# Two tiles moved from direct scores to seven-product scores in a one-core attention kernel, with a new start-up order

**Profile.** One profiled execution on the slowest core, in us unless ns is written; L12 is line 12 of the kernel. 1 busy time (PEld: TensorE's weight loads), 2 busy tenths in 40 slices (PEclk: granted clock), 3 DMA queues, 4 the chain that ended last, 5 costly groups with the idle time before them and its releaser, 6 DMA issues. The chain is left out here.

```text
span 712.7 us, 12017 instructions
## 1 busy us (share of the span) xinstructions
PE 687.7 (96%) x3904; PEld 380.8 (53%) x3904; DVE 495.8 (70%) x1008; ACT 431.8 (61%) x665; POOL 149.4 (21%) x157
## 2 busy tenths in 40 slices
PE   5899989999999999999999999999999999999986
PEld 4675545555555555555555555555555555555543
DVE  7967555677776676677676766777667667777753
ACT  6766515756574667656665576657565775666582
POOL 1599980303002030302003030301103030200000
PEclk9999999999999999999999999999999999999999
DMA  9924964989999999999999999989999999997576
GB/s 317 357 94 98 210 173 129 207 222 206 233 221 221 208 226 218 211 220 220 220 234 235 202 213 226 229 206 219 225 210 229 221 214 219 224 201 150 125 173 137
DMA packets 298968, 147.92 MB, mean 208 GB/s; under 512 B 269504, under 2 KB 282560, under 8 KB 298944
## 3 DMA queue, kind: packets, MB, share of 16 engines
q1 hardware_dynamic: 298944, 147.62, 91.9%
HBM read 76.28 MB, written 4.19 MB: 113 GB/s over the span
## 5 line engine op out<-in xcount | busy, mean ns | idle before, releaser
L542 PE MATMUL ps_o<-v_hl,parts_t 128*128 128x512 f16 x1024 | 345.9, 380 | 5.5 <-DMA parts_t<-parts 5.5
L544 PE MATMUL ps_o<-v_hl,parts_t 128*128 128x256 f16 x1024 | 279.3, 273 | 0.0
L1012 DVE TENSOR_TENSOR parts<-prob,parts 128x1024 f16<-128x1024 f32 x128 | 163.5, 1278 | 136.0 <-ACT parts L785 136.0
L542 PEld LDWEIGHTS ps_o<-v_hl,parts_t 128*128 128x128 f16 x1024 | 100.0, 98 | 126.4 <-DMA parts_t<-parts 7.5
L775 ACT ACTIVATE prob<-prob,exp_bias,exp_scale 128x1024 f32<-128x1024 f32 x128 | 158.7, 1240 | 1.1
L785 ACT CAST parts<-prob 128x1024 f16<-128x1024 f32 x128 | 133.9, 1046 | 22.1 <-DMA parts_t<-parts 19.3
L819 ACT COPY ps_s<-ps_s 128x512 f32<-128x512 f32 x56 | 31.9, 570 | 184.5 <-DVE p_max L976 179.7
L976 DVE CUSTOM_DVE_ANT_0 prob<-ps_s,prob,p_max 128x512 f32<-128x512 f32 x154 | 114.9, 747 | 24.8 <-issue 18.5
L544 PEld LDWEIGHTS ps_o<-v_hl,parts_t 128*128 128x128 f16 x1024 | 100.1, 98 | 35.0
L377 POOL TENSOR_TENSOR gf<-gf 128x128 f32<-128x128 f32 x14 | 7.4, 530 | 446.0 <-ACT gf L793 446.0
L483 PE MATMUL ps_s<-ht_hi,ga 128*128 128x512 f16 x168 | 63.9, 380 | 4.0 <-DVE p_max L976 2.1
(11 more groups left out here) (126 smaller groups left out, 806.8 us busy)
## 6 DMA issues: line engine op xcount, KB each, us to landing
prob<-in_adj_dram SPq DMA_DIRECT2D x128, 512.0 KB, 4.6
x_out<-in_x_dram SPq DMA_DIRECT2D x32, 128.0 KB, 4.2
out_dram<-x_out SPq DMA_DIRECT2D x32, 128.0 KB, 4.2
prob<-in_x_dram SPq DMA_DIRECT2D x7, 512.0 KB, 8.0
parts_t<-parts SPq DMA_TRANSPOSE x128, 4.7
prob<-in_x_dram SPq DMA_DIRECT2D x2, 256.0 KB, 2.9
w_in<-in_L_gnn_W_Q_dram SPq DMA_DIRECT2D x1, 256.0 KB, 4.2
w_in<-in_L_gnn_W_K_dram SPq DMA_DIRECT2D x1, 256.0 KB, 4.5
```

What stands on the lines that cost most here:

```text
L542: nc.tensor.matmul(ps_o[:, j % 2, :], parts_t[:, q, 0, col, :], v_hl[:, m, :], start=(m == 0), stop=False)
L544: last = nc.tensor.matmul(ps_o[:, j % 2, 0:D], parts_t[:, q, 1, col, :], v_hl[:, m, 0:D], start=False, stop=(m == TILES - 1))
L1012: nc.vector.tensor_tensor(parts[:, q % 2, 1, :], prob[:, j % ABUFS, q * PAIR:(q + 1) * PAIR], parts[:, q % 2, 0, :], ALU.subtract).then_in ...
```

**Old kernel.**

| What | Value |
|---|---|
| Time, median of three runs (range) | 715.94 us (714.69 to 718.3) |
| The profiled execution: its own time, its span | 714.43 us, 712.7 us |
| TensorE busy, share of the span | 687.7 us, 96% |
| VectorE, ScalarE, GpSimd busy | 495.8, 431.8, 149.4 us |
| TensorE busy in 200 to 240 us, of 40 us | 39.83 us |
| TensorE busy in 0 to 10, 10 to 20, 20 to 30, 30 to 40 us | 3.80, 7.45, 8.96, 8.04 us |
| VectorE busy in the same four stretches | 5.86, 9.48, 9.90, 9.96 us |
| GpSimd busy in 40 to 100 us, of 60 us | 58.64 us |

**Reference program.**

```python
def _L0_gnn_ref(H, A, W_Q, W_K, W_V):      # H: 4096 x 256, A: 4096 x 4096
    scale = 1.0 / jnp.sqrt(jnp.asarray(H.shape[1], dtype=H.dtype))
    HQ = H @ W_Q
    HK = H @ W_K
    scores = jnp.einsum('nd,md->nm', HQ, HK)
    scores = scores * A * scale
    attn = jax.nn.softmax(scores, axis=1)
    return attn @ (H @ W_V)
h = jnp.maximum(_layernorm(x, axis=-1), 0.0)
x = x + _L0_gnn_ref(h, adj, W_Q, W_K, W_V)
```

**Patch.** Tiles 2 and 3 leave the direct form and become a tile pair (the "head", index -1) computed by seven products; only tiles 0 and 1 stay direct (`FIRST = 2`). On TensorE the four blocks of the head follow each other with three `weigh_values` chunks between the starts of two blocks, where the loop has four. Their query sums are made early, by VectorE (`combine_head`). The maximum of the weights is spread over the partitions by a TensorE transpose of a broadcast column and a VectorE reduction, and no `partition_all_reduce` is left; the split of W_V into high and low parts moves from ScalarE and VectorE to GpSimd. GpSimd's scratch for the last two blocks of sums moves from `p5` to a quarter of the adjacency buffer of tile 3, so that the load of that quarter waits until all sums are built. The first x group and W_V load in another order, and the lists of TensorE, ScalarE and VectorE are reordered up to the loop. The loop itself is as before.

```diff
-    FIRST = 4
+    FIRST = 2
+    LOOPED = 4
     PRODUCTS = 7
-    LOOPS = (TILES - FIRST - 4) // UNROLL
+    LOOPS = (TILES - LOOPED - 4) // UNROLL
...
+        w_max_rows = (ps_s[:, 0, BANK:BANK + P], ps_s[:, 0, BANK + P:BANK + 2 * P])
...
-            return lin(i, 2 * PAIRS, PAIRS * n + b)
+            return lin(i, 2 * PAIRS, PAIRS * (n + 1) + b)
+        def is_head(i, n):
+            return isinstance(i, int) and 2 * i + n == -1
...
-            for g in range(GROUPS):
...
             for t in range(2):
                 for q in range(PAIRS):
+                    if t == 1 and q == PAIRS - 1:
+                        sp.wait_ge(t_built, PAIRS)
+                        load_adj(0, 3, q)
                     transpose_pair(0, t, q)
                     load_adj(0, t + ABUFS, q)
...
-            nc.gpsimd.memset(pool_warm[:, 0:1], 0.0).then_inc(pool_ready, 1)
-            pool.wait_ge(pool_ready, 1)
-            nc.gpsimd.partition_all_reduce(pool_warm[:, 1:2], pool_warm[:, 0:1], P, ABSMAX)
-
-            for n in range(2):
-                pool.wait_ge(w_max_ready, n + 1)
-                nc.gpsimd.partition_all_reduce(w_gmax[:, n:n + 1], w_max[:, n:n + 1], P, ABSMAX
-                                               ).then_inc(w_gmax_ready, 1)
+            pool.wait_ge(w_up_ready, 1)
+            nc.gpsimd.tensor_scalar(w_in[:, 0], w_in[:, 0], w_up[:, 0:1], None, ALU.mult).then_inc(wv_scaled, 1)
+            pool.wait_ge(wv_scaled, 1)
+            nc.gpsimd.tensor_copy(wv_hi[:], w_in[:, 0]).then_inc(w_hi_ready, 1)
+            pool.wait_ge(w_hi_ready, 1)
+            nc.gpsimd.tensor_tensor(wv_lo[:], w_in[:, 0], wv_hi[:], ALU.subtract).then_inc(w_lo_ready, 1)
...
-            r1 = p5[:, 0, :]
-            r2 = p5[:, 1, :]
             r3 = b22[:, :]
             for c in range(PAIRS):
+                spare = prob[:, 3, 3 * PAIR:].rearrange("p (k n) -> p k n", k=2) if c >= 2 else p5
+                r1 = spare[:, 0, :]
+                r2 = spare[:, 1, :]
                 step = 15 * c
                 pool.wait_ge(ht_lo_done, 2 * c + 2)
+                if c == 2:
+                    pool.wait_ge(ht_full, GROUPS)
...
+            for n in range((TILES - LOOPED) // 2):
                 step = 5 * n
-                pool.wait_ge(gf_ready, n + 1)
+                pool.wait_ge(gf_ready, n + 2)
...
+            def spread_max(n):
+                pe.wait_ge(w_max_ready, n + 1)
+                nc.tensor.transpose(w_max_rows[n], w_max[:, n:n + 1].to_broadcast([P, P]), ident[:]
+                                    ).then_inc(w_spread, 1)
...
+                head = is_head(i, n)
+                bank = bank_b[1] if head else ps_g[:, 1, :]
                 if isinstance(i, int) and 2 * i + n == 0:
                     pe.wait_ge(g_lo_done, FIRST)
-                else:
-                    pe.wait_ge(gf_ready, lin(i, 2, n))
-                col = (UNROLL * i + FIRST + 2 * n) * P
+                elif not head:
+                    pe.wait_ge(gf_ready, lin(i, 2, n + 1))
...
             def products_1_5(i, n, b):
-                first = isinstance(i, int) and 2 * i + n == 0
+                head = is_head(i, n)
                 if b == 0:
-                    pe.wait_ge(ga_ready, lin(i, 2, n + 1))
-                if first and b == 0:
+                    pe.wait_ge(ga_ready, lin(i, 2, n + 2))
+                if head and b == 0:
                     pe.wait_ge(scaled, PAIRS * FIRST - 1)
                 else:
                     pe.wait_ge(c11_scaled, block_count(i, n, b))
                 product(bank_a, n, A11, *keys(b, 0, 0), True).then_inc(p1_full, 1)
-                if first:
+                if head:
                     pe.wait_ge(t_built, b + 1)
-                if not (first and b == 0):
+                if not (head and b == 0):
                     pe.wait_ge(p5_kept, block_count(i, n, b))
                 product(bank_e, n, S1, *sums(b, 0, 0), True).then_inc(p5_full, 1)
...
             transpose_h(0)
+            spread_max(0)
             weight_product()
             transpose_h(1)
+            spread_max(1)
             pe.wait_ge(w_lo_ready, 1)
             project_v(0)
-            transpose_h(2)
             pe.wait_ge(w_lo_ready, 2)
             g_tile(0, 0, ps_s[:, 0, BANK:PAIR])
+            pe.wait_ge(ht_lo_done, 2)
+            g_pair(0, -1)
+            transpose_h(2)
             project_v(1)
             first_chunk(0)
+            transpose_h(3)
             first_chunk(1)
-            transpose_h(3)
             project_v(2)
+            pe.wait_ge(gf_ready, 1)
             first_chunk(2)
             transpose_h(4)
+            project_v(3)
             first_chunk(3)
             transpose_h(5)
-            project_v(3)
             first_chunk(4)
+            project_v(4)
+            transpose_h(6)
             first_chunk(5)
-            transpose_h(6)
-            project_v(4)
+            project_v(5)
             transpose_h(7)
             first_chunk(6)
-            project_v(5)
+            project_v(6)
             pe.wait_ge(ht_lo_done, GROUPS)
             g_tile(0, 1, ps_g[:, 1, :])
             first_chunk(7)
-            g_tile(0, 2, ps_g[:, 0, :])
-            project_v(6)
             score_chunk(1, 0)
             score_chunk(1, 1)
+            score_chunk(1, 2)
+            score_chunk(1, 3)
+            score_chunk(1, 4)
+            score_chunk(1, 5)
             project_v(7)
-            for s in range(2, LEAD):
-                score_chunk(1, s)
-
-            pe.wait_ge(v_lo_done, GROUPS)
-
             score_chunk(1, 6)
             score_chunk(1, 7)
+            pe.wait_ge(v_lo_done, GROUPS)
+            products_1_5(0, -1, 0)
             weigh_values(0, 0, 0)
-            score_chunk(2, 0)
-            score_chunk(2, 1)
-            g_tile(0, 3, ps_g[:, 1, :])
+            g_pair(0, 0)
+            products_2_6(0, -1, 0)
             weigh_values(0, 0, 1)
-            score_chunk(2, 2)
-            weigh_values(0, 0, 2)
-            score_chunk(2, 3)
-            weigh_values(0, 0, 3)
-            score_chunk(2, 4)
-            score_chunk(2, 5)
-            g_pair(0, 0)
-            weigh_values(0, 0, 4)
-            score_chunk(2, 6)
-            score_chunk(2, 7)
-            weigh_values(0, 0, 5)
-            score_chunk(3, 0)
-            score_chunk(3, 1)
-            weigh_values(0, 0, 6)
-            score_chunk(3, 2)
-            weigh_values(0, 0, 7)
-            score_chunk(3, 3)
-            weigh_values(0, 1, 0)
-            score_chunk(3, 4)
-            score_chunk(3, 5)
-            weigh_values(0, 1, 1)
+            for b in range(PAIRS - 1):
+                s = 2 + 3 * b
+                products_1_5(0, -1, b + 1)
+                weigh_values(0, s // CH, s % CH)
+                products_3_7(0, -1, b)
+                products_2_6(0, -1, b + 1)
+                weigh_values(0, (s + 1) // CH, (s + 1) % CH)
+                product_4(0, -1, b)
+                weigh_values(0, (s + 2) // CH, (s + 2) % CH)
             products_1_5(0, 0, 0)
-            weigh_values(0, 1, 2)
-            score_chunk(3, 6)
             weigh_values(0, 1, 3)
+            products_3_7(0, -1, 3)
             products_2_6(0, 0, 0)
             weigh_values(0, 1, 4)
-            score_chunk(3, 7)
+            product_4(0, -1, 3)
             weigh_values(0, 1, 5)
             def turn(i, v, more):
@@ -695,10 +717,11 @@
                 if b == BPC - 1:
                     last.then_inc(norm_ready, 1)
-            def high_weights(n, raw, hi):
...
+            def copy_g_pair(i, n):
+                head = is_head(i, n)
+                bank = bank_b[1] if head else ps_g[:, 1, :]
+                act.wait_ge(gp_full, lin(i, 2, n + 2))
+                if not head:
+                    act.wait_ge(ga_ready, lin(i, 2, n + 1))
+                nc.scalar.copy(gf[:, 0:4].rearrange("p k n -> p (k n)"), bank).then_inc(gf_ready, 1)
...
             bias_of(0, 0)
             exp_pair(0, 0, 0)
-            v_high(6)
             high_parts(0, 0, 0)
             exp_pair(0, 0, 1)
             high_parts(0, 0, 1)
             exp_pair(0, 0, 2)
+            high_parts(0, 0, 2)
             v_high(7)
-            high_parts(0, 0, 2)
             exp_pair(0, 0, 3)
+            seed_b(0, -1, 0)
+            keep_p5(0, -1, 0)
             high_parts(0, 0, 3)
-
+            copy_g_pair(0, 0)
+            seed_d(0, -1, 0)
             bias_of(0, 1)
             exp_pair(0, 1, 0)
             high_parts(0, 1, 0)
-            g_high(0, 3, ps_g[:, 1, :])
-            exp_pair(0, 1, 1)
-            high_parts(0, 1, 1)
-            copy_g_pair(0, 0)
-            exp_pair(0, 1, 2)
-            high_parts(0, 1, 2)
-            exp_pair(0, 1, 3)
-            high_parts(0, 1, 3)
+            for b in range(1, PAIRS):
+                seed_b(0, -1, b)
+                keep_p5(0, -1, b)
+                exp_pair(0, 1, b)
+                seed_d(0, -1, b)
+                high_parts(0, 1, b)
```

(185 more changed lines are left out.)

42 lines of the change are left out of this document (10 added, 32 removed).

**Predicted.** From about 40 us TensorE has hardly a gap, so time was the start-up stage's end plus TensorE's work; 4.5 + 1.7 - 0.7 = 5.5 us of gain gave 710.4 us, range 707.0 to 715.0 us.

**Effect.** Run time went up by 1.3%.

The changed kernel takes 725.2 us (median of six runs, 723.36 to 726.42) against 715.9 us, a ratio of 1.0132 with a 95% interval of 1.0116 to 1.0149: it is slower by 9.3 us, where 710.4 us was forecast.

What follows compares the result with a forecast made beforehand.

Steps and rivals of the forecast that it cites:

- Twelve fewer matmuls: Between tile 1's scores and the loop: 96 matmuls of 512 columns removed and 84 added, saving 2.6 us.
- the lost wait of 1.9 us: Same stretch: TensorE's wait for GpSimd's query sums goes; with the fewer matmuls, 4.5 us saved.
- The bound from GpSimd: Sums start near 18 us, end near 92 us; loop can't begin before about 108 us: at most some 7 us gain.
- The step that failed first: the start-up: Before the end of tile 1's scores: x group 1 loaded and normalised earlier, saving about 1.7 us.
- The two waits of 1.9 and 1.5 us: Start-up: TensorE's waits for a transposed and a normalised x group; half expected back, about 1.7 us.
- The step that was mis-sized: the closer blocks: Head's closer blocks leave the chains through ScalarE and VectorE less cover: a charge of 0.7 us.
- the strongest counter-case: GpSimd's sums don't end earlier, fourth block waits from 90 to 100 us, loop begins at 116 to 119: about 718 us.
- The forecast gain of 5.5 us: Whole kernel: 4.5 us on the path plus 1.7 us in the start-up less 0.7 us for closer blocks.

Runs made afterwards that it cites:

- the first pair: Changed kernel with the 8-byte tile put back in front, against the changed kernel without it: 723.0 us against 725.2 us.
- the last pair: Changed kernel with sums on GpSimd and the early adjacency load, with the 8-byte tile in front against without it: 716.3 us against 718.7 us.

**Why the prediction was wrong.**

**The main cause.** The change made the kernel slower, 725.2 us against 715.9 us, for the most part by two orders that it set itself. First, the six operations that combine the query sums of tiles 2 and 3 were put on VectorE ahead of the last parts of the start-up, took 6.8 us there, and started the stage behind them 5.7 us later. Second, the last quarter of tile 3's adjacency was loaded 15 us later than its buffer allowed, and VectorE stood still for 2.4 us. With the first undone alone (sums on GpSimd) the kernel took 722.8 us, with the second alone (load two transposes earlier) 723.6 us, with both 718.7 us. That is 6.5 of the 9.3 us. What was left goes for the most part with a shift of addresses: the change deletes an 8-byte tile that stood in front of all others. With it back as well the kernel took 716.3 us, level with the kernel before (ratio 1.0004, 0.9986 to 1.0021).

**What the prediction had right.** Twelve fewer matmuls and the lost wait of 1.9 us should have saved 4.5 us between the end of tile 1's scores and the loop. This stretch took 45.6 us before and 40.8 us after (76.2 to 117.0 us), 4.8 us less. The agreement is in part luck: 0.65 us of it was moved and not saved, as the query product of tile 3 (12 matmuls of 128 columns, 0.055 us apart) stood in this stretch at 73.4 us and is now done in the start-up. The like-for-like saving was 4.1 us. The bound from GpSimd was also of the right kind: its key sums started at 19.5 us and ended at 95.0 us, where 18 and 92 us were forecast. Once the query sums were made by GpSimd instead of VectorE, TensorE met this bound at the fourth block, with a wait of 1.8 us; with that extra work GpSimd's key sums ended at 96.5 us.

**The step that failed first: the start-up.** It was to end 1.7 us earlier and ended 6.7 us later (76.2 against 69.5 us). The prediction said that VectorE was nearly full there and got the head's sums as new work, and then gave this work no price and no place. A price of the small operations was not in its rows, but their place was in the diff: between the `ht` part of group 6 and the value part of group 5, and TensorE's next work needed exactly those two parts. It was the place that cost, and not a lack of time on VectorE: in the kernel before VectorE was busy for 9.9 of 10 us from 20 to 40 us, but for 6.7 us from 40 to 50 and 5.0 us from 50 to 60 us. With the six operations on GpSimd it waited 2.9 us for ScalarE at the same point and began the value part 4.0 us earlier (50.9 against 54.9 us), and in the changed kernel it stood idle for 3.4 us from 58.5 us on. No run put the six operations behind the two parts, where this gap lies. TensorE waited 4.1 us and came back at a granted clock of 0.50, the level of 1.2 GHz, which cost another 1.5 us. With the six operations on GpSimd the clock stayed at 1.00 and the stage started at 70.5 us, 5.7 us earlier; 4.0 and 1.5 us are 5.5 of them. A start at 70.5 us is still 1.0 us later than before, of which 0.65 us is the pair's larger query product (12 matmuls of 256 columns at 0.11 us, less 12 of 128 columns at 0.055 us): the earlier x group and the missing cross-partition reductions did not shorten the start-up at all. The two waits of 1.9 and 1.5 us that were to be halved did fall, to 0.3 us in all, but in the changed kernel the first weight load kept TensorE waiting 0.8 us longer (6.9 against 6.1 us) and the maximum of the weights, now spread by TensorE, 0.9 us.

**Why 6.8 us.** The four additions and subtractions of 128 columns had the same form and took 1.44, 1.13, 0.69 and 0.28 us. GpSimd ran beside them almost without a gap. In the kernel before, the small product that makes the negative mean from two SBUF operands took 0.16 us at 23.0 us, when GpSimd had not begun its sums, and 0.99 us at 28.5 us, when it had. The Trainium skill, page "SBUF — State Buffer", section "Who interferes with whom", says that a VectorE instruction with two SBUF inputs contends with a GpSimd instruction that reads SBUF. These rows agree with it; no run took GpSimd's work away beside the same operations, so the share that contention had in the 6.8 us was not isolated.

**The step that was mis-sized: the closer blocks.** They were charged with 0.7 us. The first two turns of the loop lost 5.0 us (3.0 and 2.0) against the kernel before, more than the head had saved. Of the first turn's 3.0 us the late load accounts for 2.1: with it issued at 95 us instead of 111 us, the stretch from loop start to the turn's query product took 14.5 us instead of 16.6, and the kernel before needs 13.6. The prediction had the new wait on GpSimd's last sum in front of it, but asked only when the sum was ready (95 us) and not where the load stood in SyncE's list, behind two transposes that wait for VectorE. The second turn's loss of 1.5 to 2.2 us stayed in all seven traces of the changed schedule and its variants. TensorE's waits in that turn make up most of it: 1.1 us for a score block and 0.3 to 0.8 us of others in the four kernels without the 8-byte tile in front, 1.2 to 2.1 us for transposes in the three with it. It looks like a debt, TensorE being ahead of where it is in step with the other engines; no run isolates this.

**The rest: a term that the prediction did not have.** The tile of 8 bytes that the change deletes shifts every SBUF tile by 32 bytes, and that slows the transposes. The shortest landed in 3.6 us in all four traces with the tile in front and in 4.2 to 4.3 us in all five without it; the last eight, in the end stage, in 3.7 and 4.4 us. In the median of the whole run, most of it beside the adjacency loads of the loop, it does not show (5.5 to 5.9 us in eight of nine traces, with the tile or not, 4.7 us in the ninth), but in the end stage TensorE waits for them. What it is worth in time is less sure: put back, the tile lowered the medians by 2.2, 3.2 and 2.4 us in three kernels of the new schedule, with intervals apart in the first pair only, and in the last pair's traces the end stage by 2.1 us (7.9 against 5.7 us of waits); the same shift in the kernel before made no measurable difference (1.0007, 0.9988 to 1.0025). The sign of the strongest counter-case was right (slower) and its mechanism was not: 718 us was to come from waiting for GpSimd's sums.

**The sum at measured sizes.** Start-up +6.7, stretch to the loop -4.8, first two turns +5.0, the other turns +0.5: the last `g_pair` comes 7.3 us later (623.0 against 615.7 us). The end stage added 4.2 us, 2.5 us of waits for transposes and 1.7 us at a lower clock, and the shift alone lengthened it by 2.7 us in the kernel before (99.7 against 97.0 us, one execution each). The forecast gain of 5.5 us is not reached even with all three mended: in that kernel's trace the start-up is 1.7 us longer than in the kernel before, the stretch to the loop 3.3 us shorter (with 1.8 us of wait for GpSimd's sums in it), the first two turns 2.2 us longer, the other turns 0.8 us and the end stage 0.4 us, together a span of 714.5 against 712.7 us.

**What to carry to other kernels.**

When a change puts new work into an engine's list, price each operation and read from the list which result behind it another engine takes next; the delay of that result is the cost, not the busy time, and a gap further down the list doesn't help. When a buffer is lent out and its load must wait, check where the load stands in the in-order list of its queue as well as when the buffer is free. A gain ahead of a loop counts only as far as the loop's first turns don't give it back: compare the start of the second and third turn, not the first. To see whether a kind of transfer became slower, compare its shortest landing and a stretch with little other traffic, not its median over the run.

**What the runs showed of the hardware.**

- VectorE operations of one form took 0.28 to 1.44 us, while GpSimd ran beside them; a 128x4 one with two SBUF operands took 0.16 us while GpSimd was idle and 0.44 to 1.23 us beside its sums.
- After 4.1 us without work TensorE's granted clock was 0.50 for the next matmuls, and full again about 3 us later; after waits of 1.8 us it stayed at 1.00. In the end stage a wait of 2.9 us was followed by a granted clock of 1.00 in one execution and of about 0.6 in two others.
- With all tiles 32 bytes lower a transpose landed in no less than 4.2 to 4.3 us (five traces) instead of 3.6 us (four traces), and the last eight of a run in a median of 4.4 instead of 3.7 us. The median over the whole run did not show it: 5.5 to 5.6 us with the shift, and 4.7, 5.5, 5.8 and 5.9 us without.
